# One core, a three-stage decoder layer: a half's row maxima sent by ScalarE in one transfer, the empty slot rows written in 45 transfers, and a different order of the last scatters

## What was changed

Four things change. ScalarE, right behind its copy of a half's maxima and after waiting for that copy, issues one transfer of 16x128 values to the four strips; before, SyncE issued four, one for each strip. The empty rows go out as 45 transfers of two tiles of 128 rows, one in each of ScalarE's first 45 duos, where there were 9 of ten tiles in its first 9 duos. GpSimd's scatter of a batch's rows does not wait for the maxima of self attention any more. In the last chunk, GpSimd takes the inverse deviations of three tiles before its scatters of the chunk ahead, and those of the other two tiles after them, and then scatters all five; before, it took four, scattered one, took the fifth, and scattered the rest.

```diff
--- before.py
+++ after.py
@@ -65,6 +65,7 @@
 GT = 8
 GROUPS = TILES // GT
 SPARE = CAP // P
+EMPTY_PARTS = (E + 1) * (SPARE // 2)
 ROW = D + 2
 
 
@@ -231,7 +232,7 @@
         load_w = steps("load_w", 12 * 16)
         src_in = both("src_in", 16)
         res_in = steps("res_in", 16)
-        max_in = both("max_in", 2 * 4 * 16)
+        max_in = both("max_in", 2 * 16)
         x2_sent = steps("x2_sent", 16)
         consts = steps("consts", 2)
         filled = steps("filled", 7)
@@ -429,22 +430,10 @@
                 sp.dma_start(DRAMS.sums[bass.ds(b * S, S), :].rearrange("(t p) d -> p t d", p=P),
                              x2[:, :, :]).then_inc(x2_sent.sem, 16)
 
-            def place_maxima(T, b, half):
-
-                sp.wait_ge(neg_ev[T].sem, neg_ev[T].count(b, half + 1))
-                if max_in[T].due(b - 1):
-                    sp.wait_ge(max_in[T].sem, max_in[T].count(b - 1))
-                for j in range(HG):
-                    row = STRIP * j + MAX_ROW
-                    sp.dma_start(stack[T][row:row + 1, Q, 2 * half:2 * half + 2, :],
-                                 nrows[T][half][4 * j:4 * j + 4, :]).then_inc(max_in[T].sem, 16)
-
             first_weights_from = 6
 
             def emit(i, X, Y, bX, bY):
 
-                if there(bY):
-                    place_maxima(Y, bY, 1)
                 if X == SELF and there(i - 3):
                     store_x2(i - 3)
                 if X == SELF and there(bX - 1) and there(bX):
@@ -452,8 +441,6 @@
                     if ln[SELF].due(bX - 1, 6):
                         sp.wait_ge(ln[SELF].sem, ln[SELF].count(bX - 1, 6))
                     load_res(sp, bX)
-                if there(bX):
-                    place_maxima(X, bX, 0)
                 if there(bX) and there(bX + 1):
                     sp.wait_ge(v_mm[X].sem, v_mm[X].count(bX))
                     load_src(sp, X, bX + 1)
@@ -462,7 +449,7 @@
                     first_weights[n](sp)
             slots_of(emit, sp)
             sp.wait_ge(x2_sent.sem, x2_sent.count(NB - 1))
-            sp.wait_ge(slots_zero, (E + 1) * 16)
+            sp.wait_ge(slots_zero, EMPTY_PARTS * 16)
             sp.wait_ge(gone.sem, gone.count(NB - 1))
             first_rows.load(sp)
 
@@ -568,7 +555,7 @@
                     take_tile(scores, s_max[X], bX, m)
                 if there(bY):
                     if m % 4 == 0:
-                        pe.wait_ge(max_in[Y].sem, max_in[Y].count(bY, 64 + 16 * m))
+                        pe.wait_ge(max_in[Y].sem, max_in[Y].count(bY, 16 + 4 * m))
                     shifted = shift_tile(X, bX, Y, bY, m)
                     take_tile(shifted, e_exp[Y], bY, m)
                 for t in range(T2):
@@ -733,14 +720,15 @@
         def _(act):
             def empty_rows(n):
 
-
                 act.wait_ge(zeroed.sem, zeroed.count(0))
-                if n < E:
-                    act.dma_start(DRAMS.slots[n * SPARE * P:(n + 1) * SPARE * P, :]
-                                  .rearrange("(k p) d -> p k d", p=P), fill[:, :, :]).then_inc(slots_zero, 16)
+                e, k = divmod(n, SPARE // 2)
+                if e < E:
+                    act.dma_start(DRAMS.slots[2 * n * P:2 * (n + 1) * P, :].rearrange("(k p) d -> p k d", p=P),
+                                  fill[:, 2 * k:2 * k + 2, :]).then_inc(slots_zero, 16)
                 else:
-                    act.dma_start(DRAMS.sums[TOKENS:TOKENS + SPARE * P, :].rearrange("(k p) d -> p k d", p=P),
-                                  fill[:, :, 0:D]).then_inc(slots_zero, 16)
+                    act.dma_start(DRAMS.sums[TOKENS + 2 * k * P:TOKENS + 2 * (k + 1) * P, :]
+                                  .rearrange("(k p) d -> p k d", p=P), fill[:, 2 * k:2 * k + 2, 0:D])\
+                       .then_inc(slots_zero, 16)
 
             def stack_columns(name, Y, b, half):
                 part = K if name == "stack_k" else Q
@@ -777,6 +765,9 @@
                 if max_in[X].due(b - 1):
                     act.wait_ge(max_in[X].sem, max_in[X].count(b - 1))
                 nc.scalar.copy(nrows[X][half][:, :], work("max_rows", X, half)[0:H, 0:P]).then_inc(neg_ev[X].sem, 1)
+                act.wait_ge(neg_ev[X].sem, neg_ev[X].count(b, half + 1))
+                act.dma_start(stack[X][MAX_ROW:P:STRIP, Q, 2 * half:2 * half + 2, :],
+                              nrows[X][half][:, :]).then_inc(max_in[X].sem, 16)
 
             def columns(X, b):
                 act.wait_ge(col_mm[X].sem, col_mm[X].count(b))
@@ -812,7 +803,7 @@
                 a = at[X]
                 for m in range(DUOS):
                     n = (2 * i + X - 1) * DUOS + m
-                    if 0 <= n <= E:
+                    if 0 <= n < EMPTY_PARTS:
                         empty_rows(n)
                     if there(bY):
                         exponentials(Y, bY, m, shift_tile(X, bX, Y, bY, m))
@@ -1223,7 +1214,7 @@
 
                 pool.wait_ge(slotted.sem, slotted.count(b))
                 pool.wait_ge(rows_sent.sem, rows_sent.count(b))
-                pool.wait_ge(slots_zero, (E + 1) * 16)
+                pool.wait_ge(slots_zero, EMPTY_PARTS * 16)
                 ready()
                 for t in range(T2):
                     for c in range(TOP):
@@ -1241,8 +1232,6 @@
                     if there(bY + 1):
                         masked_keys(bY + 1)
                     if there(i - 4) and i - 4 < NB - 2:
-                        if there(bX):
-                            pool.wait_ge(max_in[SELF].sem, max_in[SELF].count(bX, 64))
                         scatter(i - 4)
                 else:
                     if there(bY + 1):
@@ -1443,6 +1432,7 @@
     l_sent = sem("l_sent")
     LAST = CHUNKS - per_expert
     ACT_GROUPS = 5
+    EARLY = 3
     fences = [sem("c_fence_pool"), sem("c_fence_dve")]
     out_rows = out.rearrange("b s d -> (b s) d")
 
@@ -1580,12 +1570,11 @@
         for q in range(3, GROUPS):
             group_inverse(q)
         last_inverse(0, 0, CT, 2 * CT, 0)
+        last_inverse(1, 0, EARLY, 2 * EARLY, 0)
         pool.wait_ge(c_sent, 16 * GROUPS)
         place_last(0, 0, CT)
-        last_inverse(1, 0, CT - 1, 2 * (CT - 1), 0)
-        place_last(1, 0, 1)
-        last_inverse(1, CT - 1, CT, 2 * CT, 1)
-        place_last(1, 1, CT)
+        last_inverse(1, EARLY, CT, 2 * CT, 1)
+        place_last(1, 0, CT)
 
     @block.tensor
     def _(pe):
@@ -1777,13 +1766,14 @@
             group_normalised(q)
         last_normalised(0, 0, CT, 0)
         dve.wait_ge(noted.sem, noted.count(LAST + 1))
-        for c in range(CT - 1):
+        for c in range(EARLY):
             last_sum(LAST + 1, 1, last_pe, c)
-        last_moments(LAST + 1, 1, 0, CT - 1)
-        last_sum(LAST + 1, 1, last_pe, CT - 1)
-        last_moments(LAST + 1, 1, CT - 1, CT)
-        last_normalised(1, 0, CT - 1, 0)
-        last_normalised(1, CT - 1, CT, 1)
+        last_moments(LAST + 1, 1, 0, EARLY)
+        for c in range(EARLY, CT):
+            last_sum(LAST + 1, 1, last_pe, c)
+        last_moments(LAST + 1, 1, EARLY, CT)
+        last_normalised(1, 0, EARLY, 0)
+        last_normalised(1, EARLY, CT, 1)
 
 
 # ---- launch: one core; weights transposed and query and key columns reordered by the host (layout only)
```

## The program it belongs to

```python
x = layernorm(x + self_attention(x, wq, wk, wv))              # 16 heads of 16
x = layernorm(x + cross_attention(x, ctx, ctx, mask, ...))    # scores masked, softmax, Wo
...
# attention: softmax over 256 keys of q @ k.T / 4
pos = cumsum(expert_mask, 0) - 1                 # place of a token in its expert's list
valid = expert_mask & (pos < 1280)
h = gelu(buf @ w1 + b1)                          # buf: 8 x 1280 rows of 256; hidden size 1024
out = h @ w2 + b2
y = sum over the chosen experts of out[e, pos] * gate
x = layernorm(x + y)
```

## Baseline

| What | Value |
| --- | --- |
| median of 3 runs | 2211.69 us (2208.21 to 2216.57) |
| the profiled execution's own time | 2211.57 us |
| its span | 2209.8 us |
| TensorE matmul busy | 2160.4 us, 98% |
| VectorE busy | 1197.3 us, 54% |
| ScalarE busy | 992.4 us, 45% |
| GpSimd busy | 654.6 us, 30% |
| mean granted clock of TensorE | 0.98 |
| transfers of the maxima (`stack<-nrows`) | 512, of 2.0 KB, issued by SyncE |
| transfers of empty rows to `slot_rows_dram` | 8, of 1290 KB, issued by ScalarE |

### One profiled run, no edit

How to read it: one execution, slowest core, us unless ns; L and a number is a source line. 1 busy time by engine, 2 the same in 40 slices (tenths; PEclk the granted TensorE clock), 3 DMA queues, 4 the chain that set the end, 5 groups by cost and what they waited for, 6 DMA issues and landing times. The chain is left out here.

```text
span 2209.8 us, 48722 instructions
## 1 busy us (share of the span) xinstructions
PE 2160.4 (98%) x18871; PEld 1501.9 (68%) x18877; DVE 1197.3 (54%) x2512; ACT 992.4 (45%) x1514; POOL 654.6 (30%) x1011
## 2 busy tenths in 40 slices
PE   8899999999999999999999999999999999999996
PEld 4566666666666666666666666666567878777785
DVE  3466677776676776676776767764311111111146
ACT  2355555555555555555555555555213122222233
POOL 2122333333333333333333333333221212121244
PEclk7899999999999999999999999999899999999998
DMA  6301111111110110100010100110023234332363
GB/s 187 104 21 31 34 44 50 53 42 50 55 30 27 33 36 26 31 22 24 28 33 26 30 24 23 29 33 19 13 57 72 36 75 89 77 69 37 84 210 154
DMA packets 97251, 117.04 MB, mean 53 GB/s; under 512 B 12320, under 2 KB 89965, under 8 KB 94976
## 3 DMA queue, kind: packets, MB, share of 16 engines
q1 hardware_dynamic: 68176, 82.38, 12.0%
q0 software_dynamic: 17184, 19.66, 5.0%
q10 hardware_dynamic: 11664, 11.88, 1.9%
HBM read 65.84 MB, written 56.05 MB: 55 GB/s over the span
## 5 line engine op out<-in xcount | busy, mean ns | idle before, releaser
L877 DVE TENSOR_REDUCE smax<-ps_s 128x4 f32<-128x1024 f32 x500 | 610.0, 1220 | 308.9 <-PE ps_s L578 265.8
L763 ACT ACTIVATE prob<-ps_e 128x1024 f32<-128x1024 f32 x500 | 512.0, 1024 | 502.3 <-PE ps_e L587 397.7
L578 PE MATMUL ps_s<-stack 17*128 17x256 f32 x4000 | 572.9, 404 | 16.7 <-DVE smax L877 9.1
L587 PE MATMUL ps_e<-stack 18*128 18x256 f32 x4000 | 567.6, 401 | 2.7 <-DMA stack<-nrows 1.6
L578 PEld LDWEIGHTS ps_s<-stack 17*128 17x128 f32 x4000 | 347.3, 186 | 197.6 <-issue 105.9
L587 PEld LDWEIGHTS ps_e<-stack 18*128 18x128 f32 x4000 | 341.9, 184 | 8.7 <-DMA stack<-nrows 4.3
L1670 ACT ACTIVATE hid<-m_ps_h,b_sb 128x320 f32<-128x320 f32 x256 | 134.7, 527 | 392.2 <-PE m_ps_h L1624 392.2
L1624 PE MATMUL m_ps_h<-m_cols,w_sb 128*128 128x320 f32 x1024 | 290.7, 433 | 0.6 <-DVE m_cols L1693 0.6
L1641 PE MATMUL m_ps_o<-w_sb,hid 128*128 128x256 f32 x1280 | 279.1, 379 | 1.0 <-DVE m_res L1722 1.0
L1641 PEld LDWEIGHTS m_ps_o<-w_sb,hid 128*128 128x128 f32 x1280 | 243.1, 190 | 36.2 <-DVE m_res L1722 1.4
L603 PE MATMUL ps_w<-prob,val 128*32 128x256 f32 x4096 | 253.7, 389 | 0.2 <-ACT prob L763 0.2
(11 more groups left out here) (147 smaller groups left out, 2297.7 us busy)
## 6 DMA issues: line engine op xcount, KB each, us to landing
w_sb<-in_w SPq DMA_DIRECT2D x16, 1024.0 KB, 7.9
slot_rows_dram<-m_rows ACTq DMA_DIRECT2D x8, 1290.0 KB, 11.6
m_rows<-slot_rows_dram SPq DMA_DIRECT2D x15, 645.0 KB, 4.4
xT<-in_xT SPq DMA_DIRECT2D x32, 256.0 KB
ctxT<-in_ctxT SPq DMA_DIRECT2D x32, 256.0 KB, 2.8
x_res<-in_x SPq DMA_DIRECT2D x32, 256.0 KB, 3.0
stack<-nrows SPq DMA_DIRECT2D x512, 2.0 KB
sums_dram<-x SPq DMA_DIRECT2D x32, 256.0 KB
```

The lines of the kernel that those rows point to most:

```text
L578: mm = nc.tensor.matmul(scores[:, p % 2, t, :], stack[X][rows, Q, p // HG, t * P:(t + 1) * P], stack[X][rows, K, p // HG, :], start=True, ...
L587: mm = nc.tensor.matmul(shifted[:, p % 2, t, :], stack[Y][rows, K, h // HG, t * P:(t + 1) * P], stack[Y][rows, Q, h // HG, :], start=True, ...
L763: nc.scalar.activation(prob[:, h:h + 2, :].rearrange("p h s -> p (h s)"), shifted[:, :, :, :].rearrange("p h t s -> p (h t s)"), ACT.Exp, ...
L877: nc.vector.tensor_reduce(max_columns(X, p), scores[:, :, :, :], AX.X, ALU.max)\
```

## Timing with the edit

The kernel now needs 0.68% more time.

The kernel became slower. Its median is 2226.74 us over 11 runs (2218.32 to 2238.42), against 2210.46 us over 11 runs of the kernel before (2207.38 to 2216.57). The ratio is 1.0068, with a 95% interval of 1.0046 to 1.009. The profiled execution took 2224.6 us and has a span of 2222.8 us.

A forecast was written before the change was run, and what follows sets the result against it. TensorE was taken to bound the long middle of the attention, counted as zero change; the start's minus 3, minus 3 and plus 1 us, with under 1 us at the end, gave about 5 us less than 2211.7: 2206 us, range 2196 to 2218.

The forecast's parts named there:

- the middle of the attention: Long middle of the attention: TensorE sets the time, ScalarE idles nearly half of it and maxima have slack; counted as zero.
- The way to a slower kernel: Attention: ScalarE's issues delay TensorE 0.2 us at each of 128 halves, 25 us, ending about 2232 us; slower over 0.5%: 0.14.
- The cost of an issue: ScalarE, attention: waiting for its own copy and one issue takes about 0.6 us at each of 128 halves, 80 us in all.
- the sum: Whole kernel: all terms together give about 5 us less than 2211.7, so 2206 us.
- the blocked issue: Start: with a fifth of the bytes in each duo, ScalarE's issue should not block; minus 3 us.
- maxima that land sooner: Start: the maxima land some microseconds sooner, other work filling part of that wait; minus 3 us.
- the shared queue: Start: the maxima now stand in the queue behind the small empty-row transfers; plus 1 us.
- The scatters and the end: Middle: GpSimd's earlier scatters have slack, counted zero; end: the last scatter moves by less than 1 us.

## Looking back

### Why the prediction was wrong

The prediction was 2206 us, from 2196 to 2218 us, with the likeliest outcome within 0.5%. The measured median is 2226.74 us, 0.68% slower, with an interval of 0.46% to 0.9%.

**The step that failed: the middle of the attention was priced at zero.** It was argued from an average, ScalarE busy for 221.85 of 400 us, and from the time that the maxima have to land. Both hold, and neither is the question. ScalarE runs its program in order, and in duo 5 of self attention (a duo is one step of two heads, eight to a slot) it has the maxima's copy, then the two copies to `send`, then the exponential of duo 6, on which TensorE's next shifted scores wait for their PSUM tile. That row of work was already closed without a gap: in the trace of before the exponential starts at 787.72 as the copies end, and TensorE starts the next duo at 788.94, 0.2 us after the exponential has ended. The wait and the issue put 0.76 us in front of it, and TensorE idled 0.7 us once a batch, 20.3 us in 30 times. In the middle, from the 17th to the 120th copy of maxima, TensorE was busy for 1207.8 us in both kernels and idle for 18.7 us more than before, and the stretch took 18.7 us longer.

**This is the main cause of the slowdown: ScalarE's new issue stands ahead of an exponential that TensorE waits for. It was shown by moving the issue.** With SyncE issuing the same single transfer and all else of the change left in, the kernel took 2202.21 us. With ScalarE still issuing all 128, but the one of duo 5 put behind the next exponential, it took 2200.05 us. With only the sending given to ScalarE, in the kernel before, it took 2241.77 us. The kernel before took 2213.25 us beside these.

**The way to a slower kernel had the right mechanism and the wrong distribution.** It named ScalarE's issues in line ahead of copies and exponentials, at 0.2 us for each of 128 halves, 25 us in all. Measured were 0.7 us at one half in four and nothing at the other three, so that its total came near the 20.3 us measured is luck. In duo 1 of cross attention, for example, the issue at 709.40 delays a copy to 710.04, the exponential still starts at 710.81, and no matmul waits.

**The cost of an issue, estimated at about 0.6 us with its wait, was a little low:** 0.54 us for the issue and 0.76 us for the whole delay. "DMA: Bandwidth & Descriptors" of the Trainium skill, section "Issuing engines are not separate DMA queues", says that issuing from several engines only saves the time on the sequencer that starts a transfer, which is usually small beside the transfer. The traces agree on what moved: the issue took 0.54 us on SyncE as on ScalarE. How small that is beside the transfer itself, no run here shows; what they show is that here the time of the issue was what TensorE waited for.

**The clock was not in the sum.** Two of the waits were followed by stretches at 1.2 GHz, which cost 3.9 and 2.3 us in the profiled run, the wait of 0.7 us included in each. That a wait of 0.7 us comes before the fall is in the trace; why two of some thirty waits did it and the others did not stays open. The executions of the kernel after, each listed with its mean clock, go from 2218.32 us at 0.985 to 2238.42 us at 0.975, so such stretches probably account for its wider spread; only one execution was traced, so that is argued and not shown.

**The start: a larger gain than expected, and most of it not from the terms of the sum.** 5 us net were expected (3 us for the blocked issue, 3 us for maxima that land sooner, less 1 us for the shared queue); 7.8 us were measured at the third copy of maxima. TensorE's wait behind the blocked issue fell from 3.23 to 1.27 us, which is 2.0 us of the expected 3. Its two waits for maxima, 0.92 and 0.33 us, went away, which is 1.2 us of the expected 3; the row of the kernel before already showed that only 0.92 us of the wait up to 49.38 us were idle time. The other 4.6 us came from the clock, which the sum did not have: up to that copy its mean was 0.79 instead of 0.74, and the same matmuls took 63.0 us instead of 67.6 us. Why it was higher stays open. With the empty rows in 45 transfers alone, SyncE sending the maxima, the gain is also 7.8 us, so the shared queue cost nothing that shows there. In the traces of the two other kernels with the 45 transfers, the one with SyncE sending a single transfer and the one with the moved issue, it is 6.1 and 4.3 us, at a mean clock of 0.75 up to that copy; with one traced execution of each, how much belongs to the kernel and how much to the execution is not shown.

**The scatters and the end: right.** GpSimd's earlier scatters cost nothing that shows: with them in place and SyncE sending, TensorE is busy for 398.91 us of the stretch from 600 to 1000 us, against 398.93 us before. The new order of the last scatters was put at under 1 us and measured 0.8 us.

In the profiled run, then: the start brought 7.8 us, two stretches of low clock with their waits took 6.2 us, the waits of each batch took 18.7 us between the 17th and the 120th copy of maxima, and the rest until the end gave back about 4.5 us. Of these, 0.8 us are the order of the last scatters, and 3.7 us lie between the 120th copy of maxima and the experts, where the mean clock was 0.95 instead of 0.93 (152.0 us of busy TensorE instead of 156.1 us); that this is owed to the change is not shown. The span grew by 13.0 us; the medians differ by 16.3 us.

### What to carry to other kernels

Before a DMA issue is put on a compute engine, find its place in that engine's program and read the timeline there: between it and the next instruction that the critical engine waits for there has to be an idle gap longer than the issue and its wait. An engine's average share of busy time does not tell that, since issues are not counted in it and the slack sits in other duos. If the gap is missing, put the issue behind the awaited instruction, or on an idle queue; either turned a loss of 0.7% into a gain of 0.5 to 0.6% here, of which the smaller pieces of the bulk transfer alone brought 0.3%. What brought the rest is only in part known: 0.8 us (0.04%) is the order of the last scatters, and the intervals of these kernels overlap.

### What the runs showed of the hardware

- A transfer of 16x128 values to four rows of two groups took 0.54 us to issue, on ScalarE and on SyncE alike, and four separate ones about 2.4 us together.
- Where issues of 1290 KB followed one another, ScalarE was held in one for up to 5.26 us, in the kernel with the sending by ScalarE alone; issues of 258 KB took mostly 0.37 us.
- An idle time of 0.66 us of TensorE, after some 70 us at full clock (1.00 in every stretch from 100 to 168 us), was followed by 1.2 GHz in the next microseconds, with matmuls of 0.64 us instead of 0.38 us. Other waits of the same length were not.
